# Every fourth scan step fed by GpSimd from SBUF, with its decay in PSUM, and last states copied by ScalarE

## The diff under test

The ring of states has six buffers. Where `s % 4 == 3`, TensorE broadcasts B three steps ahead into `cps`, ScalarE copies it to the SBUF buffer `bsb`, GpSimd multiplies it by `du` into `pdrive`, and ScalarE writes the decay of that step into the PSUM buffer `drive[g % 2]`; VectorE only scans. ScalarE copies the last states, three at a time, and none after the last chunk of a direction; the first chunk of a direction starts from the constant 0.0, and the memset of `carry` is gone. To make room, the broadcast patterns of two of three tiles are single columns read with a broadcast access pattern, and two weight tables lie in unused rows of others.

```diff
-RING = 4
+RING = 6
+KEEP = RING // 2
+POOLED = 4
+BEFORE = 3
+def pooled(s):
+    return s % POOLED == POOLED - 1
+def pooled_upto(g):
+    return (g + 1) // POOLED
+def direct_upto(g):
+    return g + 1 - pooled_upto(g)
+def kept_upto(b):
+    per = STEPS // KEEP
+    return sum(i // per % CHUNKS != CHUNKS - 1 for i in range(b + 1))
...
+        def pick(s):
+            t, n = divmod(s, N)
+            if t == 2:
+                return S[:, 2 * N + 128 * n:2 * N + 128 * n + 128]
+            return S[:, t * N + n:t * N + n + 1].broadcast_to([96, 128])
...
-                            if g >= 2:
-                                pe.wait_ge(h_ready.sem, h_ready.at(img, base + g - 1))
-                            for a, n in BANKS:
-                                last = pe.matmul(drive[g % 2][:, a:a + n], pick, partB[k % 2][:, a:a + n],
-                                                 start=True, stop=True)
-                            b_ready.inc(last)
+                            if not pooled(s):
+                                if g >= 2:
+                                    pe.wait_ge(h_ready.sem, h_ready.at(img, base + g - 1))
+                                for a, n in BANKS:
+                                    last = pe.matmul(drive[g % 2][:, a:a + n], pick(s), partB[k % 2][:, a:a + n],
+                                                     start=True, stop=True)
+                                b_ready.inc(last)
+                            if pooled(s + BEFORE):
+                                c_banks(bsb_ready, pooled_upto(base + g + BEFORE))
+                                for a, n in BANKS:
+                                    last = pe.matmul(cps[:, a:a + n], pick(s + BEFORE), partB[k % 2][:, a:a + n],
+                                                     start=True, stop=True)
+                                bp_ready.inc(last)
                             c_banks(csb_ready, base + g + 1)
...
+                    def keep_states(g):
+                        b, odd = divmod(g - 1, KEEP)
+                        if odd or b == 0 or (b - 1) // (STEPS // KEEP) % CHUNKS == CHUNKS - 1:
+                            return
+                        r = b - 1
+                        end = CH - 1 if r // (STEPS // KEEP) < CHUNKS else 0
+                        s0, h0 = KEEP * r % STEPS, KEEP * r % RING
+                        kept.inc(act.activation(carry[:, s0:s0 + KEEP],
+                                                hbuf[:, h0:h0 + KEEP, end:end + 1].rearrange("p r o -> p (r o)"),
+                                                ACT.Copy))
...
-                        decay_ready.inc(act.activation(decay[:, g % 2, :], delta[k % 2][:, t, :], ACT.Exp,
-                                                       scale=A[:, a:a + 1]))
+                        decay_ready.inc(act.activation(drive[g % 2] if pooled(s) else decay[:, g % 2, :],
+                                                       delta[k % 2][:, t, :], ACT.Exp, scale=A[:, a:a + 1]))
+                        keep_states(g)
+                        if pooled(s + BEFORE):
+                            act.wait_ge(bp_ready.sem, bp_ready.at(img, pooled_upto(base + g + BEFORE)))
+                            if pooled_upto(g + BEFORE) > 1:
+                                act.wait_ge(pdrive_ready.sem, pdrive_ready.at(img, pooled_upto(base + g + BEFORE) - 1))
+                            bsb_ready.inc(act.activation(bsb, cps, ACT.Copy))
...
-                        ve.wait_ge(b_ready.sem, b_ready.at(img, base + g + 1))
-                        drive_ready.inc(ve.tensor_tensor(drive[g % 2], du[k % 2][:, t, :], drive[g % 2], ALU.mult))
+                        if not pooled(s):
+                            ve.wait_ge(b_ready.sem, b_ready.at(img, direct_upto(base + g)))
+                            drive_ready.inc(ve.tensor_tensor(drive[g % 2], du[k % 2][:, t, :], drive[g % 2], ALU.mult))
                         ve.wait_ge(decay_ready.sem, decay_ready.at(img, base + g + 1))
-                        ve.wait_ge(drive_ready.sem, drive_ready.at(img, base + g + 1))
+                        if pooled(s):
+                            ve.wait_ge(pdrive_ready.sem, pdrive_ready.at(img, pooled_upto(base + g)))
+                            fade, fed = drive[g % 2], pdrive
+                        else:
+                            ve.wait_ge(drive_ready.sem, drive_ready.at(img, direct_upto(base + g)))
+                            fade, fed = decay[:, g % 2, :], drive[g % 2]
                         if g >= RING:
                             ve.wait_ge(g_ready.sem, g_ready.at(img, base + g - RING + 1))
-                        if s % RING == 0:
-                            ve.wait_ge(carry_ready.sem, carry_ready.at(img, carried))
+                            if g % KEEP == 0:
+                                ve.wait_ge(kept.sem, kept.at(img, saved + kept_upto(g // KEEP - 2)))
-                        h_ready.inc(ve.tensor_tensor_scan(hbuf[:, g % RING, way], decay[:, g % 2, way],
-                                                          drive[g % 2][:, way], carry[:, s:s + 1], ALU.mult,
+                        h_ready.inc(ve.tensor_tensor_scan(hbuf[:, g % RING, way], fade[:, way], fed[:, way],
+                                                          carry[:, s:s + 1] if k % CHUNKS else 0.0, ALU.mult,
                                                           ALU.add))
-                        if s % RING == RING - 1:
-                            end = CH - 1 if q == 0 else 0
-                            ve.wait_ge(h_ready.sem, h_ready.at(img, base + g + 1))
-                            carry_ready.inc(ve.tensor_copy(carry[:, s - RING + 1:s + 1],
-                                                           hbuf[:, :, end:end + 1].rearrange("p r o -> p (r o)")))
-                            carried += 1
...
+                        if pooled(s + BEFORE):
+                            p = pooled_upto(base + g + BEFORE)
+                            t = (s + BEFORE) // N
+                            if (s + BEFORE) % N == POOLED - 1:
+                                pool.wait_ge(du_ready.sem, du_ready.at(img, 3 * (first + k) + t + 1))
+                            pool.wait_ge(bsb_ready.sem, bsb_ready.at(img, p))
+                            if g >= POOLED:
+                                pool.wait_ge(h_ready.sem, h_ready.at(img, base + g + BEFORE - POOLED + 1))
+                            pdrive_ready.inc(pool.tensor_tensor(pdrive, bsb, du[k % 2][:, t, :], ALU.mult))
```

More of the change, by code:

```diff
@@ L44 @@
 PASS = 2 * CHUNKS
-RING = 4
+RING = 6
+KEEP = RING // 2
 CRING = 4
+POOLED = 4
+BEFORE = 3
+NPICK = 2 * N + N * 128
 GRING = 5
@@ L75, in _columns @@
         for name, n in (("in", 448), ("cw0", 9), ("cwz", 9), ("cb0", 1), ("cbz", 1), ("ds0", 4), ("ds1", 4),
-                        ("out0", C), ("out1", C), ("b1", 3), ("b2", 1)):
+                        ("out0", C), ("b1", 3), ("b2", 1)):
             W_COLS[l + name] = (at, n)
@@ L82, in _columns @@
                 at += n
-    for name, n in (("e1a", HID), ("e1b", HID), ("e2w", 27), ("e3", 3 * C), ("e3b", 1), ("se1", C // 2), ("se1b", 1),
+    for name, n in (("e1a", HID), ("e2w", 27), ("e3", 3 * C), ("e3b", 1), ("se1", C // 2), ("se1b", 1),
                     ("se2", C), ("se2b", 1), ("onw0", 1), ("onw1", 1), ("onb0", 1), ("onb1", 1), ("ident", 128),
@@ L90, in _columns @@
         at += 6
+    W_COLS["e1b"] = (W_COLS["L00dt"][0], HID)
+    for i, l in enumerate(MODEL):
+        W_COLS[l + "out1"] = (W_COLS["L10dt"][0] + C * i, C)
     W_COLS["alog"] = (at, 4 * STEPS)
@@ L190, in program @@
         Wt = sb("Wt", [128, NW])
-        S = sb("S", [96, STEPS * 128], BF16)
+        S = sb("S", [96, NPICK], BF16)
         wq1 = sb("wq1", [C, 2 * HID], F8)
@@ L210, in program @@
         idle = sb("idle", [128, 24])
-        arena = sb("arena", [128, 32 * CH + CH // 2])
+        arena = sb("arena", [128, 36 * CH + CH // 2])
         def area(at, n, p=128):
@@ L233, in program @@
         res = soft
+        bsb = take_area(CH)
+        pdrive = take_area(CH)
         xm = area(0, L, C)
@@ L331, in program @@
         du_ready = tick("du_ready", 36)
-        b_ready = tick("B_broadcast", 12 * STEPS)
+        b_ready = tick("B_broadcast", 12 * direct_upto(STEPS - 1))
+        bp_ready = tick("B_broadcast_for_pool", 12 * pooled_upto(STEPS - 1))
+        bsb_ready = tick("B_copied", 12 * pooled_upto(STEPS - 1))
+        pdrive_ready = tick("pool_drive_ready", 12 * pooled_upto(STEPS - 1))
         c_ready = tick("C_broadcast", 12 * STEPS)
@@ L335, in program @@
         decay_ready = tick("decay_ready", 12 * STEPS)
-        drive_ready = tick("drive_ready", 12 * STEPS)
+        drive_ready = tick("drive_ready", 12 * direct_upto(STEPS - 1))
         h_ready = tick("h_ready", 12 * STEPS)
@@ L339, in program @@
         y_added = tick("y_added", 12 * STEPS)
-        carry_ready = tick("carry_ready", 2 * (2 + PASS * STEPS // RING))
```

(33 more changed lines are left out.)

## The computation

```python
def step(h, inp):
    d_t, u_t, B_t, C_t = inp
    h = h * jnp.exp(d_t[..., None] * A) + (d_t * u_t)[..., None] * B_t[:, :, None, :]
    return (h, jnp.einsum('bkdn,bkn->bkd', h, C_t))
```

## The kernel as it stood

| | before |
|---|---|
| time, median of 3 | 35,901.1 us (35,895.0 to 35,915.4) |
| span of the profiled execution | 35,904.9 us |
| TensorE (matmul) busy | 27,936.8 us, 78% |
| VectorE busy | 30,928.0 us, 86% |
| ScalarE busy | 20,246.3 us, 56% |
| GpSimd busy | 20,496.5 us, 57% |

### Its profile

One profiled execution on the slowest core, in us unless ns is written; L12 is line 12 of the kernel. 1 busy time (PEld: TensorE's weight loads), 2 busy tenths in 40 slices (PEclk: granted clock), 3 DMA queues, 4 the chain that ended last, 5 costly groups with the idle time before them and its releaser, 6 DMA issues. The chain is left out here.

```text
span 35904.9 us, 328469 instructions
## 1 busy us (share of the span) xinstructions
PE 27936.8 (78%) x93248; PEld 13058.9 (36%) x93248; DVE 30928.0 (86%) x25557; ACT 20246.3 (56%) x24196; POOL 20496.5 (57%) x11205
## 2 busy tenths in 40 slices
PE   7777777777777777777777777777777777777777
PEld 3333333333333333333333333333333333333333
DVE  8888988889888898888988889888888888898888
ACT  5555565555655556555565555655556555565555
POOL 6555665556655566555665556655566555665556
PEclk9888998889988899888998889988899888998889
DMA  0000000000000000000000000000000000000000
GB/s 10 3 5 3 4 4 3 5 3 4 4 3 5 3 4 4 3 5 3 4 4 3 5 3 4 4 3 5 3 4 4 3 5 3 4 3 3 5 3 4
DMA packets 101097, 131.75 MB, mean 4 GB/s; under 512 B 56624, under 2 KB 93488, under 8 KB 96944
## 3 DMA queue, kind: packets, MB, share of 16 engines
q1 hardware_dynamic: 95376, 95.65, 1.1%
q0 software_dynamic: 3840, 14.16, 0.2%
HBM read 20.08 MB, written 14.16 MB: 1 GB/s over the span
## 5 line engine op out<-in xcount | busy, mean ns | idle before, releaser
L1127 POOL TENSOR_TENSOR arena<-arena 128x768 f32<-128x768 f32 x9216 | 17456.8, 1894 | 8727.1 <-DVE arena L952 8473.5
L952 DVE TENSOR_TENSOR_SCAN arena<-arena,carry,ps 128x768 f32<-128x768 f32 x9216 | 16717.2, 1814 | 1070.0 <-DVE ps L944 369.8
L532 PE MATMUL ps<-arena,Wt 128*128 128x512 f32 (+1 forms) x36864 | 14121.0, 507 | 59.4 <-POOL arena L1127 38.2
L736 ACT ACTIVATE arena<-arena,A 128x768 f32<-128x768 f32 x9216 | 8599.0, 933 | 7914.4 <-DVE arena L952 7839.9
L944 DVE TENSOR_TENSOR ps<-arena,ps 128x768 f32<-128x768 f32 x9216 | 8743.6, 949 | 423.0 <-POOL arena L1112 228.6
L512 PE MATMUL ps<-arena,S 96*128 96x512 bf16 (+1 forms) x18432 | 4780.4, 342 | 5541.1 <-DVE arena L952 5508.1
L532 PEld LDWEIGHTS ps<-arena,Wt 128*128 128x128 f32 x36864 | 6572.9, 198 | 5978.9 <-issue 4877.1
L745 ACT ACTIVATE arena<-ps 128x768 f32<-128x768 f32 x9216 | 7457.2, 809 | 1484.2 <-PE ps L517 1435.5
L517 PE MATMUL ps<-arena,S 96*128 96x512 bf16 (+1 forms) x18432 | 4731.3, 340 | 539.0 <-ACT arena L687 423.6
L512 PEld LDWEIGHTS ps<-arena,S 96*128 96x128 bf16 x18432 | 1259.4, 100 | 8775.2 <-DVE arena L952 8231.2
L517 PEld LDWEIGHTS ps<-arena,S 96*128 96x128 bf16 x18432 | 1744.0, 100 | 2181.8 <-ACT arena L687 656.8
(11 more groups left out here) (125 smaller groups left out, 16577.3 us busy)
## 6 DMA issues: line engine op xcount, KB each, us to landing
arena<-arena SPq DMA_DIRECT2D x1152, 48.0 KB, 1.9
arena<-ys SPq DMA_DIRECT2D x32, 576.0 KB, 4.5
ys<-in_x POOLq DMA_DIRECT2D x16, 864.0 KB, 6.9
out<-ys SPq DMA_DIRECT2D x16, 864.0 KB, 6.2
Wt<-in_w SPq DMA_DIRECT2D x1, 2806.0 KB, 12.2
arena<-in_pick SPq DMA_DIRECT2D x1, 2304.0 KB, 23.2
arena<-in_f SPq DMA_DIRECT2D x1, 672.0 KB, 24.8
```

The costliest lines, as they stand in the source:

```text
L532: last = pe.matmul(yps[:, a:a + n], w("ident"), gbuf[:, r % GRING, a:a + n], start=(n_ == 0 and q == 0), stop=(n_ == N - 1), skip_group_ch ...
L736: decay_ready.inc(act.activation(decay[:, g % 2, :], delta[k % 2][:, t, :], ACT.Exp, scale=A[:, a:a + 1]))
L952: h_ready.inc(ve.tensor_tensor_scan(hbuf[:, g % RING, way], decay[:, g % 2, way], drive[g % 2][:, way], carry[:, s:s + 1], ALU.mult, ALU.add))
L1127: g_ready.inc(pool.tensor_tensor(gbuf[:, g % GRING, :], hbuf[:, g % RING, :], csb[:, g % CRING, :], ALU.mult))
```

## A guess before measuring

VectorE bounds the scan stage (192 chunks of about 150 us); 16 us saved per chunk would give 32.8 ms, but 5 to 6 us given back leave 10 to 11 us, 2.0 to 2.1 ms: 33,850 us, range 32,900 to 35,000.

## Measured

Change in run time: -5.3%.

The changed kernel takes 33,996.4 us (median of 4 runs, 33,977.9 to 34,023.1), the kernel before 35,900.3 us: a ratio of 0.947, 95% interval 0.9457 to 0.9483. The gain is 1.90 ms.

The account below looks back on a forecast made before the run.

Parts of the forecast that it names:

- The copies: Scan stage, VectorE: 12 copies of last states per chunk leave it, 5.4 us busy; they give 4 to 5 us.
- The multiplications: Scan stage, VectorE: 12 of 48 multiplications per chunk, at 949 ns each, leave it, 11.4 us.
- What is given back: Scan stage: 5 to 6 us per chunk of the saving lost to TensorE's waits and incomplete overlap of engines.
- three engines near 97% of a chunk: Scan stage: three engines, TensorE at 130 and GpSimd at 128 of 134 us, with shallow rings do not overlap fully.
- The step of the prediction that fits the waits: TensorE, pooled steps: waits for ScalarE's copy before C, about 0.8 us, 12 times per chunk; next B 0.3 us late, 1.6 with projection.
- GpSimd near its limit: Scan stage, GpSimd: 12 more multiplications at 1894 ns, 22.7 us, bring it to 128 us of a 134 us chunk.
- The way to the other side: Shared PSUM region becomes a serial TensorE-ScalarE loop at lower clock, outweighing 16 us per chunk: near 37.0 ms; slower 0.09.
- ScalarE's total load: Scan stage, ScalarE: 12 PSUM copies at 809 ns and small state copies more, 117 us at most, not the limit.

## Looking back

### Why the prediction was right in its sum and wrong in its parts

The prediction said 33,850 us and the kernel took 33,996. It had about 2 ms as the balance of a gain of 11 us per chunk from multiplications, 4 to 5 us from copies, and 5 to 6 us given back (10 to 11 us by 192 chunks is 1.9 to 2.1 ms). Direction and size were foreseen, and that TensorE's waits for ScalarE give part of the gain back. Two of the three terms were not: the copies were put about 3 us too low and what is given back 3 to 4 us too low, and the two misses cancel. That the sum came so close is luck.

**The main cause.** Of the 1.90 ms, 1.47 ms come from the half of the change that takes the copies of last states off VectorE (0.19 ms of it from scans that start from a constant), and 0.44 ms from the pooled steps, every fourth one, whose drive GpSimd makes: with the copies' half alone the kernel took 34,436 us, and with the whole change but the copies put back on VectorE 35,434 us. VectorE sets the pace before the change, and a copy of four numbers was not always the 0.17 us of its median. It took 446 ns on average and up to 3.2 us: 295 of the 2,304 took over 0.4 us, and all of these began while GpSimd worked and ended when it had finished an instruction. With pooled steps, and so a busier GpSimd, the copies take 675 ns each.

**The copies: mis-sized.** The prediction valued them at 4 to 5 us per chunk, from a step with a short copy that lasted 0.33 us longer. Measured: 1,474 us between two spans by 192 chunks, 7.7 us. The busy time of the copies is 5.4 us of that; a scan that starts from the constant 0.0 instead of a column of `carry` takes 1,754 instead of 1,814 ns, which gives another 1.0 us (188 us in all) and was not foreseen; the rest is less idle time around them. The mean of 446 ns stood in the page before, and it is more than the whole 0.33 us by which the step read in the timeline was longer. That gap was the sign: the copy in that step took 0.17 us.

**The multiplications: removed as said, 11 us per chunk.** 2,149 us went (8,694 to 6,545 us, from the kernel with the copies alone to the changed one).

**What is given back: mis-sized, and partly in another place.** The prediction gave back 5 to 6 us per chunk, for TensorE's waits and for three engines near 97% of a chunk that do not overlap fully. From the copies' half alone to the whole change, VectorE's waits for the B broadcast that it multiplies itself rose from 35 to 1,465 us, and its softplus operations, all in SBUF, grew from 1,778 to 2,119 us, a term that the prediction put at nothing. That is 1,771 us, 9.2 us per chunk. With the 2,149 it gives 378 us; the spans differ by 410.

The step of the prediction that fits the waits is the one that TensorE waits for a ScalarE copy in its shared PSUM region, 0.8 us each time, and that the next B comes 0.3 us late, 1.6 us where a projection falls in the same step. TensorE's wait is there, 2,299 us over 2,304 copies, 1.0 us each. VectorE's is there too, but uneven: before step 5 of a chunk it is 3.1 us, and 1.7 us stand before step 16, where none was expected. The shared region is only a part: with the broadcast for the pooled step put behind TensorE's additions to `yps`, so that the copy is no longer exposed, the kernel took 33,761 us, 236 us less. What was overlooked is how little room TensorE had in the steps that also project the next chunk. There it is busy 21.3 of 22.3 us for eight steps even without pooled steps, so a faster VectorE had at most 1 us to gain; with the waits on top those eight steps grew from 22.3 to 25.0 us. Moving the projections by a step or two left the time as it was (34,009 us) and moved the wait; with both edits the kernel took 33,732 us. That TensorE's own work is the floor there is argued from its busy time, as no run lightened it.

In the three groups of four steps with softplus work, 20 to 23, 28 to 31 and 36 to 39, the pooled steps gain nothing either (42.1 us with and without them). With GpSimd's new product cut to an eighth they take 39.4 us, and the whole kernel 33,729 us. The last chunk of a layer has no next chunk to prepare, and shows what the pooled steps are worth on their own: in the first image's first layer its scans went from 129.9 to 119.8 us, 10.1 us less, against 1.4 us in the mean of the four chunks before it. In the mean of all layers it is 8.3 us (129.8 to 121.5) against 1.1 us.

**GpSimd near its limit: its work right, its share too high, and wrong as a limit.** 128 us of work in a chunk of 134 us were forecast, 96%; the trace shows 126 us in a chunk of 140 us, 90%. And with 3.3 ms of its work left out the kernel gained only 0.27 ms. Its load counts through the lengthening of VectorE's SBUF operations. The Trainium skill, SBUF — State Buffer, section "Who interferes with whom", says that a VectorE instruction with two SBUF inputs contends with a GpSimd instruction that reads SBUF. By that rule, the trace agrees: the softplus operations with two SBUF inputs grew from 989 and 934 to 1,479 and 1,331 ns, while the multiplication with one input in PSUM stayed at 943 to 947. The third softplus operation, with one SBUF input, got shorter, 868 after 1,164 ns, and why is open.

**The way to the other side** did not come: no loop of TensorE and ScalarE outweighed the gain, and the clock fell little. It was between 0.87 and 1.00 by chunk in the first layer, against 0.90 to 1.00 before, and 0.893 over the execution, against 0.905. It did not follow TensorE's busy share, 81% in the changed kernel and 80% with the copies' half alone, where the clock was 0.915. ScalarE's total load was, as forecast, not a limit (103 us of a chunk of 140); what counted was where its one copy stood in TensorE's order.

Open: how the 1,465 us of waits divide between TensorE's own work and its waits for ScalarE. Hiding the one wait took away 527 us of them, of which other waits took back about half. Open too: what part of any of these differences is the clock's. It was 0.905 in the kernel with the broadcast behind the additions, against 0.893, and no run held it fixed.

### What to carry to other kernels

Where the mean duration of a tiny operation is well above its median, look for the long ones and at what ran beside them, before the operation is priced by a typical one; here 2,304 copies of 128x4 numbers, with the simpler start of the scans, were worth more than three times what taking a quarter of the large multiplications off brought in the end. Work taken off the limiting engine pays only in the steps where the next engine has room, so the sum is to be made by stretches of the stage and not by its average: here 8.3 us in a layer's last chunk, which has nothing else to do, and 1.1 us in the four before it. Moving work onto an engine can have a second price, on the operations that stay: here 0.34 ms on VectorE's softplus operations.

### What the runs showed of the hardware that was not expected

- A VectorE copy of 128x4 numbers in SBUF took 3.08 us across two GpSimd instructions that followed each other without a gap; the longest took 3.2 us, the median 0.17 us. All 295 copies over 0.4 us began inside a GpSimd instruction, and 260 of them lasted across two.
- A scan of 768 positions takes 1,814 ns with its initial value read from an SBUF column, and 1,753 ns with the constant 0.0. With the decay in PSUM and the drive in SBUF instead of the other way round it takes 1,796 and 1,737 ns.
- ScalarE's exponential of 128x768 into PSUM takes 901 ns, into SBUF 928.
